# An expert stage on eight sequences at a time, with the up-projection on two row halves of the array

**Profiler page.** How to read it: one execution, slowest core, us unless ns; L and a number is a source line. 1 busy time by engine, 2 the same in 40 slices (tenths; PEclk the granted TensorE clock), 3 DMA queues, 4 the chain that set the end, 5 groups by cost and what they waited for, 6 DMA issues and landing times.

```text
span 238.0 us, 3875 instructions
## 1 busy us (share of the span) xinstructions
PE 187.1 (79%) x1131; PEld 126.5 (53%) x1136; DVE 176.0 (74%) x453; ACT 109.8 (46%) x289; POOL 132.3 (56%) x191
## 2 busy tenths in 40 slices
PE   0027686399999999999889492959999979986695
PEld 0015475254334344334567461849999979644474
DVE  4355676966939979879667999995499999697333
ACT  2001448647466373452267895351256514355621
POOL 4787733028577968200164767992095995937200
PEclk9999999958999999999999778555999985599999
DMA  3730159000000000000000000000000000000012
GB/s 92 155 111 17 18 188 363 16 3 0 1 0 4 0 0 0 0 3 0 1 0 1 1 3 0 0 0 0 3 0 0 6 0 1 0 3 0 3 25 66
DMA packets 6035, 6.45 MB, mean 27 GB/s; under 512 B 4368, under 2 KB 5120, under 8 KB 5888
## 3 DMA queue, kind: packets, MB, share of 16 engines
q1 hardware_dynamic: 5504, 5.69, 7.7%
q0 software_dynamic: 512, 0.53, 1.1%
HBM read 5.69 MB, written 0.52 MB: 26 GB/s over the span
## 4 chain that ended last, share of the span: by engine, by line
PE 40%; DVE 35%; issue 7%; POOL 6%; ACT 6%; POOLq 2%; DMA 2%; DVEq 0%; ACTq 0%
PE psum L1013 9%; PE psum L1204 8%; DVE acc L1631 5%; PE psum L1037 4%; POOL h L473 3%; DVE work L1568 3%; DVE h L1641 2%; POOL rstd L448 2%; POOLq L526 2%; DVE hid L1477 2%; PE psum L1264 2%; DVE norm L1384 2%; DVE hid L1601 2%; DVE nm L1552 2%; PE psum L1181 2%
## 5 line engine op out<-in xcount | busy, mean ns | idle before, releaser
L1013 PE MATMUL psum<-apart,early 128*128 128x512 f32 x64 | 36.4, 652 | 3.6 <-DVE vs L1417 3.4
L722 ACT ACTIVATE hid<-psum,hidw 128x512 f32<-128x512 f32 x32 | 21.9, 685 | 26.1 <-PE psum L1037 26.1
L1477 DVE TENSOR_TENSOR hid<-psum,hid 128x512 f32<-128x512 f32 x32 | 21.7, 685 | 10.9 <-PE psum L1025 5.4
L1204 PEld LDWEIGHTS psum<-hid,level_s 128*128 128x128 f32 x192 | 28.2, 228 | 2.4 <-issue 1.7
L1204 PE MATMUL psum<-hid,level_s 128*128 128x64 f32 x192 | 27.7, 309 | 1.6 <-DVE norm L1614 1.6
L521 POOL TENSOR_TENSOR slots_a<-routed,shared 128x256 f32 (+1 forms) x32 | 22.3, 729 | 9.2 <-issue 9.2
L445 POOL TENSOR_SCALAR var<-mv 128x4 f32<-128x4 f32 x16 | 3.2, 200 | 41.7 <-DVE mv L1378 41.1
L448 POOL TENSOR_TENSOR rstd<-var,consts 128x4 f32<-128x4 f32 x20 | 20.9, 1047 | 1.7
L1037 PE MATMUL psum<-hid,early 128*64 128x256 f32 x128 | 20.5, 403 | 0.4
L921 PE MATMUL psum<-consts,norm 128*128 128x128 f32 x32 | 7.8, 339 | 15.3 <-DVE norm L1384 11.4
L473 POOL DMA_INDIRECT h<-in_table,tok_sb x16 | 15.7, 982 | 6.6 <-issue 4.1
(11 more groups left out here) (193 smaller groups left out, 443.9 us busy)
## 6 DMA issues: line engine op xcount, KB each, us to landing
routed<-in_routed SPq DMA_DIRECT2D x1, 2048.0 KB, 9.0
consts<-in_consts SPq DMA_DIRECT2D x1, 896.0 KB, 10.0
early<-in_first SPq DMA_DIRECT2D x2, 256.0 KB, 3.6
out<-work SPq DMA_DIRECT2D x4, 128.0 KB, 2.0
gone<-in_pick SPq DMA_DIRECT2D x1, 288.0 KB
h<-in_table,tok_sb POOLq DMA_INDIRECT x16, 2.6
early<-in_w SPq DMA_DIRECT2D x1, 256.0 KB, 3.6
gone<-in_diag SPq DMA_DIRECT2D x2, 112.0 KB
```

What stands on the lines that cost most here:

```text
L722: nc.scalar.activation(hid[:, k % 4, :], psum[:, 3 + k % 2, :], ACT.Gelu, bias=hidw[:, W_B1 + k % E:W_B1 + k % E + 1]).then_inc(up_ok, 1)
L1013: nc.tensor.matmul(psum[:, 3 + k % 2, :], first[:, k % E, :], apart[:, k // E, :, :].rearrange("p h c -> p (h c)"), start=True, stop=True) ...
L1204: last = nc.tensor.matmul(psum[:, U_BANKS[n], j * C + b * P + s * D: j * C + b * P + (s + 1) * D], level_s[:, q % 2, lv, w:w + P], rhs, st ...
L1477: nc.vector.tensor_tensor(hid[:, k % 4, :], psum[:, 5 + k % 2, :], hid[:, k % 4, :], ALU.mult).then_inc(weigh_ok, 1)
```

**Old kernel.**

| what | before |
|---|---|
| time, median of 3 runs (lowest, highest) | 240.29 us (240.23, 241.72) |
| span of the profiled execution | 238.0 us |
| TensorE matmul busy | 187.1 us (79%) |
| TensorE weight load busy | 126.5 us (53%) |
| VectorE busy | 176.0 us (74%) |
| ScalarE busy | 109.8 us (46%) |
| GpSimd busy | 132.3 us (56%) |
| chain that ended last, by engine | PE 40%, DVE 35%, issue 7%, POOL 6%, ACT 6%, POOLq 2% |

**Computes.**

```python
def _L0_ffn_ref(x, gamma, beta, Wr, br, W1, b1, W2, b2):
    ...
    xn = (x - mu) * jax.lax.rsqrt(var + EPS) * gamma + beta
    logits = jnp.einsum('bsd,de->bse', xn, Wr) + br
    top_vals, top_idx = jax.lax.top_k(logits, K)          # K = 2 of E = 8
    w = jax.nn.softmax(top_vals, axis=-1)
    w_full = jnp.einsum('bsk,bske->bse', w, jax.nn.one_hot(top_idx, E, dtype=w.dtype))
    for e in range(E):
        h = jax.nn.gelu(jnp.einsum('bsd,dh->bsh', xn, W1[e]) + b1[e], approximate=False)   # 64 -> 128
        y_e = jnp.einsum('bsh,hd->bsd', h, W2[e]) + b2[e]                                  # 128 -> 64
        y = y + y_e * w_full[..., e, None]
    return y
```

**Change tried.** The expert stage works on eight sequences (o = 0, 1) at a time instead of four. The weight slabs of the up-projection, of the routing weights and of the biases lie in two copies, one for each half of the partitions, and each sequence half is multiplied from its own 64 array rows, straight out of `xT`; the copies into `apart` by `copy_x_apart` are gone from this stage. One step j now covers two units u = 2j and 2j + 1, one per half; the pieces of 256 columns alternate between the halves. The top-two selection, the layer norms and `add_experts` run on eight sequences at once, with new places in the order of TensorE, ScalarE and VectorE. GpSimd's stream is not touched.

In the diff below, long runs of removed lines are left out (they stand in the listing above) and so are the wider forms of `compare`, `rank` and `centre`, which differ from the old ones in working on eight sequences instead of four.

```diff
+O = 2
+BO = B // O
+PO = BO // HALVES
+CO = BO * D
...
+UP_BANKS = (2, 3, 4)
...
     c = np.zeros((P, E + 1, P), np.float32)
     for e in range(E):
-        for p in range(PARTS):
-            c[p * E + e, e, :] = 1
+        for n in range(HALVES):
+            for p in range(PARTS):
+                c[n * D + p * E + e, e, :] = 1
...
         first = carve(E * HID).rearrange("p (e c) -> p e c", e=E)
         w2 = carve(E * D)
...
+        yT = carve(CO)
+        wT_b = carve(O * CO // 2).bitcast(BF16).rearrange("p (a c) -> p a c", a=O)
+        wT_f = carve(O * P).rearrange("p (a c) -> p a c", a=O)
         phi = carve(B * D)
+        b2 = phi[:, 0:CO]
...
             copy_xT(1, 0)
             softmax_exp(2)
-            copy_x_apart(0)
             normalise(1, 1)
+            copy_xT(1, 1)
             softmax_exp(3)
...
+            def router_tanh(o):
+                act.wait_ge(logit_off, o + 1)
+                nc.scalar.activation(off[:, :, :], off[:, :, :], ACT.Tanh).then_inc(tanh_ok, 1)
+            def copy_wT(o):
+                act.wait_ge(wT_ps, o + 1)
+                for n in range(HALVES):
+                    part = slice(n * D, n * D + PARTS * E)
+                    nc.scalar.activation(wT_b[part, o, :], turned_w[part, 0:CO], ACT.Copy)
+                for n in range(HALVES):
+                    part = slice(n * D + 32, n * D + 32 + PO * E)
+                    last = nc.scalar.activation(wT_f[part, o, :], psum[part, 1, 0:P], ACT.Copy)
+                last.then_inc(wT_ok, 1)
+            def gelu(u):
+                e = u // HALVES % E
+                act.wait_ge(up_ps, u + 1)
+                if u >= 4:
+                    act.wait_ge(down_ps, u // HALVES - 1)
+                nc.scalar.activation(hid[:, u % 4, :], psum[:, UP_BANKS[u % 3], :], ACT.Gelu,
+                                     bias=hidw[:, W_B1 + e:W_B1 + e + 1]).then_inc(up_ok, 1)
+            def copy_yT(o):
+                act.wait_ge(down_ps, E * (o + 1))
+                if o >= 1:
+                    act.wait_ge(y_ps, o)
+                nc.scalar.activation(yT, psum[:, 7, :], ACT.Copy).then_inc(yT_ok, 1)
             act.wait_ge(hid_in, 32)
             act.wait_ge(rows_zeroed, 1)
             router_tanh(0)
             gelu(0)
+            gelu(1)
             copy_wT(0)
...
+            normalise(1, 2)
+            for j in range(1, O * E):
+                o, e = j // E, j % E
+                if o == 1 and e == 1:
+                    copy_yT(0)
+                gelu(HALVES * j)
+                gelu(HALVES * j + 1)
+                if o == 0:
+                    if e == 1:
+                        copy_xT(1, 2)
+                        normalise(1, 3)
+                    if e == 2:
+                        copy_xT(1, 3)
+                    if e == 6:
+                        router_tanh(1)
+                    if e == 7:
+                        copy_wT(1)
+                elif e == 7:
+                    copy_xT(2, 0)
+                    copy_xT(2, 1)
+            copy_yT(1)
...
-            for i in range(Q + 1):
+            for i in range(1, Q + 1):
+                if 2 <= i < Q:
+                    copy_xT(2, i)
+                gates_tanh(i - 1)
                 if i < Q:
...
                 pe.wait_ge(ln_out[n], q + 1)
                 if n == 1 and q >= 1:
-                    pe.wait_ge(x_apart_ok, q)
+                    pe.wait_ge(xT_ok[1], q)
+                elif n == 2 and q == 0:
+                    pe.wait_ge(xT_ok[1], Q)
+                    pe.wait_ge(y_added, 1)
+                elif n == 2 and q == 1:
+                    pe.wait_ge(wT_ok, O)
+                elif n == 2 and q == 2:
+                    pe.wait_ge(y_added, O)
                 elif q >= 2:
                     pe.wait_ge(xT_ok[n], q - 1)
-                elif n == 2:
-                    pe.wait_ge(x_apart_ok, Q)
                 elif n >= 1:
                     pe.wait_ge(xT_ok[n - 1], Q - 1 + q)
...
                 if i == Q - 1:
                     transpose_x(1, 0)
                 scores(i)
...
+            def router(o):
+                pe.wait_ge(xT_ok[1], 2 * (o + 1))
+                if o == 0:
                     pe.wait_ge(xT_ok[0], Q)
                 else:
-                    pe.wait_ge(wT_ok, q)
-                for b in range(PQ):
+                    pe.wait_ge(wT_ok, o)
+                for b in range(PO):
                     last = nc.tensor.matmul(psum[:, 1, b * HALVES * E:(b + 1) * HALVES * E],
-                                            xT[:, q * C + b * P:q * C + (b + 1) * P], router_w[:, :],
+                                            xT[:, o * CO + b * P:o * CO + (b + 1) * P], router_w[:, :],
                                             start=True, stop=True)
                 last.then_inc(logit_ps, 1)
...
+            def turn_weights(o):
+                pe.wait_ge(weights_ok, o + 1)
+                for b in range(PO):
                     for n in range(HALVES):
...
+                        nc.tensor.transpose(turned_w[n * D:n * D + PARTS * E, b * P:(b + 1) * P],
+                                            wsplit[:, b * HALVES + n, :, :].rearrange("p a e -> p (a e)"),
                                             ident_b)
...
+                for n in range(HALVES):
+                    last = nc.tensor.matmul(psum[n * D + 32:n * D + 32 + PO * E, 1, 0:P],
+                                            wfull[:, n, :, :].rearrange("p b e -> p (b e)"), ident,
+                                            start=True, stop=True)
+                last.then_inc(wT_ps, 1)
+            def up_pair(j):
+                o, e = j // E, j % E
+                if j == 0:
                     pe.wait_ge(first_in, 64)
...
+                    pe.wait_ge(z_ok, Q)
+                    pe.wait_ge(vs_ok, Q - 1)
+                if j == 1:
+                    pe.wait_ge(vs_ok, Q)
+                if e == 0:
+                    pe.wait_ge(xT_ok[1], 2 * (o + 1))
+                if j >= 1:
+                    pe.wait_ge(up_ok, 2 * j - 1)
+                for c in range(2):
+                    for n in range(HALVES):
+                        part = slice(n * D, (n + 1) * D)
+                        at = o * CO + c * C
+                        last = nc.tensor.matmul(psum[:, UP_BANKS[(2 * j + n) % 3], c * C:(c + 1) * C],
+                                                first[part, e, :], xT[part, at:at + C], start=True, stop=True)
+                        if c == 1:
+                            last.then_inc(up_ps, 1)
+            def spread_pair(j):
+                o, e = j // E, j % E
+                if j == 0:
                     pe.wait_ge(s_masked, Q)
...
+                if e == 0:
+                    pe.wait_ge(wT_ok, o + 1)
+                if j >= 1:
+                    pe.wait_ge(weigh_ok, 2 * j)
+                for n in range(HALVES):
+                    part = slice(n * D, (n + 1) * D)
+                    last = nc.tensor.matmul(psum[:, 5 + n, :], pick[part, e, :], wT_b[part, o, :],
+                                            start=True, stop=True)
+                last.then_inc(spread_ps, 2)
+            def down_pair(j):
+                o, e = j // E, j % E
+                pe.wait_ge(weigh_ok, 2 * j + 2)
+                if j == 0:
                     pe.wait_ge(av_added, Q)
                     pe.wait_ge(hid_in, 32)
...
+                elif e == 0:
+                    pe.wait_ge(yT_ok, o)
+                for c in range(2):
+                    for n in range(HALVES):
+                        last = nc.tensor.matmul(psum[n * D:(n + 1) * D, 7, c * C:(c + 1) * C],
+                                                w2[:, e * D:(e + 1) * D],
+                                                hid[:, (2 * j + n) % 4, c * C:(c + 1) * C],
+                                                start=e == 0 and c == 0, stop=e == E - 1, skip_group_check=True)
                 last.then_inc(down_ps, 1)
...
+            def experts_out(o):
+                pe.wait_ge(yT_ok, o + 1)
+                if o == 0:
+                    pe.wait_ge(xT_ok[1], Q)
+                else:
+                    pe.wait_ge(xT_ok[2], 1)
+                nc.tensor.matmul(psum[:, 0, :], wT_f[:, o, :], b2, start=True, stop=False,
                                  skip_group_check=True)
...
+                for b in range(PO):
+                    last = nc.tensor.matmul(psum[:, 0, b * P:(b + 1) * P], yT[:, b * P:(b + 1) * P], ident,
+                                            start=False, stop=b == PO - 1, skip_group_check=True)
                 last.then_inc(y_ps, 1)
             router(0)
             attend(Q - 2)
...
+            up_pair(0)
+            attend(Q - 1)
+            pe.wait_ge(pick_in, 16 * (1 + BO))
             turn_weights(0)
...
+            for j in range(O * E):
+                o, e = j // E, j % E
+                if j + 1 < O * E:
+                    up_pair(j + 1)
+                if o == 0:
```

(157 more changed lines are left out.)

149 lines of the change are left out of this document (11 added, 138 removed).

**Outcome.** Run time went up by 11.8%.

The changed kernel takes 270.76 us (267.95 to 273.77) against 240.26 us (237.93 to 241.72); the ratio is 1.118, with a 95% interval of 1.109 to 1.127. The forecast was 248 us, 242 to 255. The profiled execution is the one of 268.09 us, with a span of 266.1 us.

The account below looks back on a forecast made before the run. TensorE was taken to bound the kernel in the expert stage. 240.3 - 12 (up-projection) + 6 (selection) + 4 (merge wait) + 9 (after the last down-projection) = 247.3, plus 1 for the clock: 248 us, range 242 to 255.

Parts of the forecast that it names:

- The saving: Expert-stage up-projections: overlapping row halves save up to 16 us over 16 pairs; 12 us counted, with weight loads in between.
- the other side: Up-projection really halves (18 us less), early gates(0) hides half the last wait: about 236 us; faster by over 1%: 0.10.
- TensorE bounds the kernel: Expert stage: TensorE sets the time, with 32 up-projections of 36.4 us and 32 down-projections of 20.5 us.
- A clock that falls: TensorE's clock may fall in the added waits: 1 us added.
- The merge between two powers: GpSimd: merge(1, 4, 12), 11.5 us, stands between two powers; three steps of about 3 us hide it, leaving about 4 us.
- The twelve register loads: GpSimd, between powers of quarters 2 and 3: quarter 3 now waits for them in full; part of the 9 us.
- The tail: After the last down-projection: register loads, experts_out(1) behind gates(0), gate biases only after the last normalise; 9 us.
- The head: Top-two selection of eight sequences ahead of the first weighting, its wide form later delaying a step: about 6 us together.

**Why the prediction was wrong.**

**The main cause.** The kernel became 28 us slower (span 238.0 to 266.1) because a step on eight sequences needs two of everything at once, while the buffers and the program orders around it stayed made for one. Most of the saved matmul time was given back as waits, and between and behind the waits TensorE's clock was at half. Two edits that touch no arithmetic, six hidden tiles instead of four and another order of GpSimd's work, took the changed kernel from 268.0 to 251.3 us, 16.7 us. The steps then take 62.8 us, against 70.7 us in the changed kernel and 63.5 us in the kernel before. Each edit alone brought 5.2 us (262.8 us both times; the half of the new order that moves only the register loads brought 7.4 us), and either on top of the other 11.5 us: as long as one kind of wait stays, removing the other shows little. What is left over the kernel before, 12 us in head and tail, is read from the traces only.

**The saving was there, and larger than counted.** The prediction took the up-projection on two row halves to save up to 16 us, and counted on 12. At full clock two old pieces of 1.14 us became eight instructions of 1.13 us together, which over 16 steps would be 18 us, the figure that it gave to the other side. Measured busy time fell by 14.6 us, from 36.4 to 21.8 us, with some steps at half clock. That the two halves overlap holds. Their taking turns in the program, as the down-projection's do, is not needed for it: with the pieces in the other order the step kept its 2.30 us, the halves still ended 0.06 us apart, and the kernel took 252.7 against 251.3 us. In the Trainium skill, the page "TensorE: Matmul & The Clock Gate", section "Part 3: Packing small matmuls — row/col tiling", lets weight loads pass running matmuls only where the row group differs. The trace agrees in so far as the two halves, which are different row groups, ran side by side; what the weight loads of one row group cost the pieces of that group no run took apart.

**The step that failed: "TensorE bounds the kernel" was carried over to the new step.** The prediction subtracted the saving from TensorE's time and did not look at what GELU waits for. The hidden tiles form a ring of four, that is, four buffers used in turn. An old step filled one, so GELU of step k waited for the down-projection of step k - 4. A new step fills two, so GELU of step j waits for the down-projection of step j - 2. TensorE has the up-projection of step j + 1 ahead of its next down-projection, and that up-projection needs the same GELU: its output goes to three PSUM banks used in turn, so it waits for the first half of the step before, where an old one waited for GELU of two steps before. So the two engines take turns, 3.21 us a step, of which 0.85 us is TensorE idle. In all TensorE waited 13.8 us for GELU ahead of up-projections, where the forecast had nothing; with six tiles 2.9 us were left and the step fell to 2.30 us. Against the two old steps of 3.70 us together the change could save 1.40 us a step and saved 0.49 us. Whether a fourth bank for the up-projection would have done as well as the two more tiles was not run.

**A clock that falls was priced at 1 us.** In the changed kernel the granted clock goes to 0.50, the level of 1.2 GHz, in stretches of the head, the steps and the tail; in the kernel before it stayed at 1.00, the level of 2.4 GHz, from 60 to 130 us with TensorE over 88% busy. At 0.50 each piece of work takes nearly twice as long (up-projections of a step 2.08 against 1.13 us). In the changed kernel's steps the falls came behind one wait of 2.45 us (at 65.5 us), behind one of 4.82 us (at 120.1 us), and at 86.0 us behind four waits of 0.85 to 1.29 us. With GpSimd's new order and four tiles the clock fell at 83.4 us behind four waits of 0.85 to 1.40 us, and the steps ran at 0.50 with 5.25 us each from 89 to 104 us. With useless matmuls put into these waits the clock was 1.00 again from 94 us, the steps took 68.5 instead of 73.1 us, and the kernel 255.3 instead of 262.8 us; 3.0 us of that lie in the unchanged rest of the span. The Trainium skill, page "TensorE: Matmul & The Clock Gate", section "Part 1: The HAM clock gate (the "warmup" mystery)", has the clock set by how busy TensorE has been; the trace agrees, with the 0.50 and 1.00 of these two kernels. How busy it was over a few steps does not tell the level by itself, though: the same steps stood at 0.50 with TensorE 74 to 83% busy, and at 1.00 with 2.36 us of work in 3.21 us. What a fall costs as a whole no run isolated, but 1 us was too little: the added matmuls alone brought back 4.6 us of the steps.

**GpSimd's order: right in kind, partly sized.** The merge between two powers was to cost 4 us; VectorE was idle there for 6.63 us. The twelve register loads between the next two powers cost 5.86 us of VectorE's time, and moving them alone brought the end of the gates forward by 6.1 us and took 268.0 to 260.6 us. Moving the merge as well brought nothing (262.8 us) while the ring of four held the pace. With the ring of six, moving both took 262.8 to 251.3 us, 11.5 us. What the merge's wait is worth depended on the pace of everything else.

**The tail was put at 9 us and is 14.2 us.** Beyond the loads, the last `experts_out` stands behind the first quarter's gate projections, which ran from 130.06 to 134.70 us in the changed kernel, in good part at half clock; VectorE waited 9.24 us for it, 1.48 us before. VectorE starts on the gate biases only at 147.6 us, 18.3 us after the last down-projection; before, it started 6.4 us after it. With loads and merge moved and six tiles 21.3 us of tail are left against 15.1 us. No run isolated that remainder.

**The head was put, together with the wide selection in the steps, at 6 us; it is 6.7 us by itself.** The first selection works on eight sequences and starts at 46.71 us instead of 43.11 us, since its router waits for the transposed activations of two quarters. Its last part now also stands behind an `add_attention`, and TensorE ran at 0.50 from 45.0 to 58.6 us, where before it did from 48.0 to 54.8 us. These are readings of the trace; no run took the head apart.

By parts of the span, the forecast had 8 us less for the steps (12 saved, 4 of waiting), and they became 7.2 us longer; it had 15 us for head and tail, and they are 20.9 us. The waits for a ring that had become too shallow, 13.8 us, were missing altogether, the clock's term was too small, and head and tail were sized about 6 us short together.

**What to carry to other kernels.**

When a step is made to work on twice as much, divide every ring's number of buffers by two and walk the cycle of waits once more before subtracting the saved engine time: here four tiles became two steps deep, and an engine that had been 98% busy waited 0.85 us in each 3.21 us. List also the work of the other engines that stands between two results which used to be wanted apart and are now wanted together. Do so for every ring in the cycle, here also the PSUM banks between up-projection and GELU. A wait on TensorE costs more than its length when the clock falls behind it, and several waits of about 1 us did that here as well as one of 2 to 5 us. And when a fix for one kind of wait shows little, try it once more with the other kinds removed, before it is called worthless.

**What was not expected of the hardware.**

- Useless work made the kernel faster: 28 added float32 matmuls, 1.13 us a step at full clock, took the steps from 73.1 to 68.5 us and the kernel from 262.8 to 255.3 us, of which 3.0 us lie in the unchanged rest.
- Float32 matmuls of 256 columns against 64 rows took 1.13 to 1.14 us for eight instructions in either order of the row halves, and the halves ran side by side in both; 512 columns against 128 rows took 1.14 us for two instructions, twice the time for the same number of useful products.
- The same steps ran at either level of the clock: three 5 us stretches in a row at 0.50 with TensorE 74 to 83% busy in one kernel, while in the changed kernel, with 0.85 us of 3.21 us idle, they kept the full clock from 97 to 103 us.
- Work that was the same in every kernel, behind the gates, took 105.0 or 107.6 to 108.0 us, and the long form had the longer time at 0.50 (20.5 us on end against 10 to 14 us). A difference of 3 us between two single executions can be this alone.
- Most of the small VectorE instructions of the selection (128x64 elements) took 0.60 to 0.68 us while GpSimd merged slots from 84 to 89 us, against 0.19 to 0.24 us for the same ones at 53 to 55 us. The Trainium skill, page "SBUF — State Buffer", section "SBUF: two separate sides", describes one port pair shared by the two engines, which one of them holds at a time; the trace agrees: the same cast took 0.62 us beside the merge and 0.22 us without it.
